# The experts' down projection of a token tower: three products summed in one 192-column result

### Which function is being tuned?

```python
h = tok(x)                       # keep 87 of 125 tokens in each of 128 sequences, D = 192
h = h + attn(layernorm(h))       # 12 heads of 64
x = layernorm(h)                 # the experts read this
def _expert(x, gw, uw, dw):      # gw, uw: 192 x 384; dw: 384 x 192
    return silu(x @ gw) * (x @ uw) @ dw
shared_out = _expert(x, shared_gate, shared_up, shared_down)
out_e = ...                      # the same for each of 3 routed experts
combined = einsum('ebsh,bse->bsh', out_e, combine_w)   # top 2 of 3
return h + shared_out + combined
```

### What was edited?

All three products (high x high, high x low, low x high) go into one result of 192 columns, as nine matmuls of 192 columns each. The product of `h_lo` with 64 columns of the low weights, which the 256-column matmuls also held, is gone. `acc` is half as wide, VectorE combines 192 columns (for expert 0 in one instruction and not two), and GpSimd's last addition, with its semaphore `total`, is gone.

```diff
-        acc = sb("acc", [TT, NT, 2 * D])
+        acc = sb("acc", [TT, NT, D])
...
             def store(g):
-                wait_apart(sp, S["total"], g, 1, 1, S["passed_s"])
+                wait_apart(sp, S["comb"], g, CS, CS, S["passed_s"])
...
             def down(g, n):
-                dst = ps[0:TT, GU0 + n % 4, 0:2 * D]
-                order = [(h_hi, 0), (h_lo, 0), (h_lo, 1), (h_hi, 1), (h_lo, 2), (h_hi, 2)]
-                for k, (hs, c) in enumerate(order):
-                    cols = 2 * D if hs is h_hi else 256
-                    last = mm(dst[:, 0:cols], hs[:, e * IC + c, TT * t:TT * (t + 1)], w_down[:, e, c, 0:cols],
-                              start=(k == 0), stop=(k == 5))
+                dst = ps[0:TT, GU0 + n % 4, 0:D]
+                for c in range(IC):
+                    for hs, part in ((h_lo, 0), (h_hi, 1), (h_hi, 0)):
+                        last = mm(dst, hs[:, e * IC + c, TT * t:TT * (t + 1)], w_down[:, e, c, D * part:D * (part + 1)],
+                                  start=(c == 0 and hs is h_lo), stop=(c == IC - 1 and hs is h_hi and part == 0))
...
             def combine(g, n):
-                bk = ps[0:TT, GU0 + n % 4, 0:2 * D]
+                bk = ps[0:TT, GU0 + n % 4, 0:D]
                 a = acc[:, t, :]
                 if e == 0:
-                    v.tensor_tensor(a[:, 0:D], bk[:, 0:D], h2[:, t, :], ALU.add)
-                    v.tensor_copy(a[:, D:2 * D], bk[:, D:2 * D]).then_inc(S["comb"], 1)
+                    v.tensor_tensor(a, bk, h2[:, t, :], ALU.add).then_inc(S["comb"], 1)
...
-            def total(g):
-
-                wait(pool, S["comb"], g, CS, CS)
-                q.tensor_tensor(acc[:, :, 0:D], acc[:, :, 0:D], acc[:, :, D:2 * D], ALU.add).then_inc(S["total"], 1)
```

More of the change, by code:

```diff
@@ L197, in audio_tower_kernel @@
             s_pe snmx sexp srec pnm t_pe pte pv_pe oev_a oev_d wo_pe h2s
-            yt_pe yev_a yev_d gate_pe up_pe tanhs silus hts h_his h_los dn_pe comb total
+            yt_pe yev_a yev_d gate_pe up_pe tanhs silus hts h_his h_los dn_pe comb
             passed_d passed_p passed_s
@@ L282, in store @@
                     sp.dma_start(dst.rearrange("(t q) d -> q t d", t=NT)[lo:hi],
-                                 acc[lo:hi, :, 0:D]).then_inc(S["st_out"], 16)
+                                 acc[lo:hi, :, :]).then_inc(S["st_out"], 16)
             def align_v(g):
@@ L1199, in step @@
                     score_rstd(g + 2)
-                if ffn:
-                    total(g + -1)
                 if attn:
```

### Where does the old version spend its time?

How to read it: one execution, slowest core, us unless ns; L and a number is a source line. 1 busy time by engine, 2 the same in 40 slices (tenths; PEclk the granted TensorE clock), 3 DMA queues, 4 the chain that set the end, 5 groups by cost and what they waited for, 6 DMA issues and landing times.

```text
span 2339.6 us, 60251 instructions
## 1 busy us (share of the span) xinstructions
PE 2217.9 (95%) x18752; PEld 2096.4 (90%) x18752; DVE 1793.6 (77%) x5454; ACT 1342.4 (57%) x5147; POOL 902.6 (39%) x1317
## 2 busy tenths in 40 slices
PE   3699999999999999999999999999999999999997
PEld 3599999999999899999999999989999999999997
DVE  4477777877788777777877777877777877787765
ACT  2565555665555665555665555665555665555662
POOL 2443334343334343334343334343334343334333
PEclk9599999999999999999999999999999999999999
DMA  4211110011110011110011110011110011110000
GB/s 112 73 31 36 35 29 21 18 34 34 34 30 22 17 34 34 34 29 18 20 34 34 34 29 21 17 34 34 34 29 21 18 34 34 34 30 22 16 20 10
DMA packets 60804, 72.27 MB, mean 31 GB/s; under 512 B 14820, under 2 KB 46820, under 8 KB 60760
## 3 DMA queue, kind: packets, MB, share of 16 engines
q1 hardware_dynamic: 51544, 63.02, 9.9%
q0 software_dynamic: 9216, 8.69, 1.5%
HBM read 28.78 MB, written 8.55 MB: 16 GB/s over the span
## 4 chain that ended last, share of the span: by engine, by line
PE 56%; issue 13%; POOL 11%; DVE 9%; ACT 8%; DMA 1%; POOLq 0%; DVEq 0%; SPq 0%; ACTq 0%
PE ps L493 14%; PE ps L403 13%; PE ps L509 8%; PE ps L406 7%; ACT p L624 6%; PE ps L475 4%; POOL h L1107 4%; POOL h_lo L1165 3%; DVE nmx L843 3%; PE ps L365 3%; PE ps L452 2%; DVE xn L818 2%; PE ps L427 1%; PE ps L435 1%; ACT pT L631 1%
## 5 line engine op out<-in xcount | busy, mean ns | idle before, releaser
L1165 POOL TENSOR_TENSOR h_lo<-th,h_hi 128x348 fp32r<-128x348 f32 x384 | 365.9, 970 | 483.0 <-ACT h_hi L643 482.1
L624 ACT ACTIVATE p<-ps,nmx 87x87 f32<-87x87 f32 x1536 | 488.8, 337 | 36.6 <-DVE nmx L843 36.5
L475 PE MATMUL ps<-yT,w_hi 128*128 128x348 f32 x1536 | 494.7, 323 | 0.0
L475 PE MATMUL ps<-yT,w_rest 128*128 128x348 f32 x1536 | 370.0, 322 | 0.0
L493 PE MATMUL ps<-w_down,h_hi 128*116 128x384 f32 x1152 | 336.0, 345 | 0.0
L624 ACT ACTIVATION_READ_ACCUMULATOR p<-ps,nmx 87x1 f32 x1536 | 322.3, 210 | 0.0
L475 PE MATMUL ps<-yT,w_lo 128*128 128x348 f32 x768 | 278.8, 363 | 21.3 <-DVE th L865 16.5
L475 PEld LDWEIGHTS ps<-yT,w_hi 128*128 128x128 f32 x1536 | 291.3, 190 | 0.0
L1107 POOL DMA_INDIRECT h<-in_x_dram,idx x96 | 126.3, 1316 | 372.3 <-issue 330.1
L475 PEld LDWEIGHTS ps<-yT,w_rest 128*128 128x128 f32 x1536 | 269.1, 189 | 0.0
L493 PE MATMUL ps<-w_down,h_lo 128*116 128x256 f32 x1152 | 260.7, 280 | 0.0
(11 more groups left out here) (121 smaller groups left out, 4832.0 us busy)
## 6 DMA issues: line engine op xcount, KB each, us to landing
v<-vt SPq DMA_DIRECT2D x64, 240.0 KB
xt<-in_x_dram SPq DMA_DIRECT2D x32, 336.0 KB
v<-vt SPq DMA_DIRECT2D x64, 144.0 KB
out_dram<-acc SPq DMA_DIRECT2D x32, 252.0 KB
v<-vt SPq DMA_DIRECT2D x64, 48.0 KB
v<-vt SPq DMA_DIRECT2D x64, 39.0 KB
v<-vt SPq DMA_DIRECT2D x64, 30.0 KB
h<-in_x_dram,idx POOLq DMA_INDIRECT x96, 4.0
```

The costliest lines, as they stand in the source:

```text
L475: last = mm(dst, w[:, c0:c0 + 128], yT[:, xk, :], start=(k == 0), stop=(k == 4))
L624: af(p[:, u % 2, b, :], ps[0:KEEP, u % 2, b * KEEP:(b + 1) * KEEP], ACT.Exp, scale=-1.0, bias=nmx[:, u // 2 % 2, u % 2, b:b + 1], accum_ou ...
L1165: q.tensor_tensor(h_lo[:, c, :], th[:, c % 4, :], h_hi[:, c, :].bitcast(F32), ALU.subtract).then_inc(S["h_los"], 1)
```

### How long did it take before?

| | |
|---|---|
| median of 3 runs | 2338.66 us |
| the profiled execution: its own time | 2341.6 us |
| its span in the profile | 2339.6 us |
| granted TensorE clock, mean | 0.986 |
| PE busy (matmuls) | 2217.9 us, 95% |
| PEld busy (weight loads) | 2096.4 us, 90% |
| DVE busy | 1793.6 us, 77% |
| ACT busy | 1342.4 us, 57% |
| POOL busy | 902.6 us, 39% |
| chain that ended last, by engine | PE 56%, issue 13%, POOL 11%, DVE 9%, ACT 8%, DMA 1% |
| PE ps L493 (the down projection), share of that chain | 14% |

### What was predicted before the run?

TensorE was taken to bound the kernel in the down projection. From 2338.7 us, 17 us for its matmuls and 4 us for VectorE and GpSimd were subtracted, giving about 2318 us, range 2300 to 3130.

### What happened to the run time?

The edit hardly moved the run time (+0.39%).

After the change the median is 2347.93 us (2346.8 to 2351.25, six runs) against 2339.13 us (2338.63 to 2340.83, six runs) before: a ratio of 1.0039, 95% interval 1.0026 to 1.0052. The kernel became slower by 8.8 us, 0.4%. The profiled execution took 2347.75 us, its span is 2346.0 us.

The account below looks back on a forecast made before the run.

Parts of the forecast that it names:

- two heaps: The two places in the predicted range where the kernel time was expected: one near 2318 us, one near 3115 us.
- TensorE bounds the kernel there: In the down projection TensorE runs matmul behind matmul, 48 in 7.21 us, and is busy 95% of the span.
- 192 streamed columns fewer give back 84 ns a result: Down projection: 1728 columns stream for a result, not 1920; at 0.44 ns a column this saves 84 ns.
- three more matmuls cost 10 ns each beyond their columns: Down projection: nine matmuls replace six for each result, adding 10 ns each beyond streaming, 30 ns.
- net gain of 54 ns a result: Down projection on TensorE: fewer columns less three more matmuls, 21 us over 384 results, taken as 17.
- VectorE and GpSimd add about 4 us: Off TensorE: most of 5.3 us waiting for combines goes, and GpSimd's 1401 ns addition behind the last group; about 4 us.
- the prediction's own terms, 5.3 and 1.4 us: TensorE's total wait for VectorE's combines, 5.3 us, and GpSimd's addition of 1401 ns, counted once behind the last group.
- The strongest way to the other side: Down projection: 192-column F32R matmuls lose the single fast pass, about 780 us more, near 3115 us; slower overall had 0.45.
- The milder form: Down projection: weight loads of 107 ns put a floor under short matmuls; nine take 963 ns, 24 us more; no separate chance.
- the prediction's own 901 ns: TensorE's time for one down projection result before the change, from 48 matmuls in 7.21 us, six a result.

### Why was the prediction wrong?

The forecast was 2318 us, faster by 0.9%; measured were 2347.93 us against 2339.13, slower by 0.4%. The time lies in the wide range of 2300 to 3130 us, but between its two heaps, and on the other side of the forecast. The prediction gave 0.45 to a slower kernel, but to a mechanism that did not come about, so that the kernel did become slower is luck for it.

**The main cause.** After the change a result takes nine matmuls, and each waits for a load of its own: the hidden activations of 116 tokens, 116 weight columns. That sets 101.5 ns for each (72 in 7.31 us), whether it streams 192 columns or 128. Before, a matmul streamed 256 or 384 columns and the next load was hidden behind it; six took about 878 ns when nothing stalled, by the starts of their loads in the timeline, 146 ns each. Nine at 101.5 ns take 914 ns, 36 ns x 384 results = 14 us more. Against that stand 5.3 us of stalls for VectorE's combines, which ended. The sum, near 8.5 us, fits the measured 8.8, whose interval is 6 to 12 us. The runs give the first term a second time: against the kernel before, the kernel with VectorE's and GpSimd's half alone is at 0.9985 and the one with both at 1.0039, so nine matmuls in place of six cost 0.54%, near 12.6 us; by the chain of waits it is 10.99 us a step against 1.78 + 1.78 + 7.04 = 10.60 us with that half alone, 0.39 us x 32 = 12.5 us.

**Step by step.**

- *TensorE bounds the kernel there.* Right. The down projection of a step grew by 0.21 us, 6.7 us over 32 groups, and the span by 6.4 us.
- *192 streamed columns fewer give back 84 ns a result, three more matmuls cost 10 ns each beyond their columns, 30 ns.* This is the step that failed. The 10 ns beyond the columns were read from matmuls whose stream covered the next load, and were carried to a width where it does not. With the streamed columns cut further, from 192 to 128, the distance stayed at 101 ns and the kernel at 2346.7 us: the 192-column matmuls were not paying for their columns at all. With the weight columns cut from 116 to 96 instead, it fell to 89 ns and the kernel took 2303.5 us. In place of the net gain of 54 ns a result stands a loss of 13 ns in the long block (901 to 914 ns), 18 ns over all twelve results of a step, and 36 ns where the kernel before did not stall.
- *VectorE and GpSimd add about 4 us.* Right in size for the old pace of TensorE, though the prediction's own terms, 5.3 and 1.4 us, make 6.7 and it does not say why it took 4; in the new kernel no gain on top shows. With their half of the change alone the kernel took 2336.88 us against 2340.75, 3.9 us less (interval 1 to 6). With TensorE's half alone, nine matmuls into two separate sums, it took 2348.34 us, ratio 1.0037, the same as with both within some 3 us of noise. The slower matmuls had already taken away the stalls that the narrower combines were to remove, and GpSimd's last addition, 1.4 us, is too small to show in that noise.
- *The strongest way to the other side, 192 columns falling out of the fast pass, near 3115 us.* It did not come about: a 192-column matmul is one record of 263 ns, and they follow each other in 101.5 ns. No row stood behind a chance of 0.45 on a slower kernel.
- *The milder form, a floor from the weight load at 107 ns, 24 us more.* This was the mechanism, named and then left out of the sum and of both heaps. No run shows the 107 ns; with 116 weight columns the floor is 101.5 ns. Nine matmuls then take 914 ns and not 963: from the prediction's own 901 ns that is 5 us more and not 24, from the 878 ns without stalls it is 14 us, and the stalls that end take a third of these back.

The Trainium skill, page "TensorE: Matmul & The Clock Gate", section "LDWEIGHTS (loading the stationary operand)", gives a load as its columns divided by 1.2, in ns: an estimate from it is 96.7 ns for 116 columns and 80 ns for 96. Measured distances where the load decides are 101.5 and 85 ns, both 5 ns above it, and the slope between them, 16.5 ns for 20 columns, agrees. It is the distance that agrees: the record of a single load lasts longer, 182 ns with 116 weight columns, and overlaps the next. The same page, section "Back-to-back issue gap", says that the spacing in a stream of loads and matmuls is set by both; the runs with 128 streamed columns agree, with 101 ns at 116 weight columns and 85 ns at 96.

That the load decides is shown by the pair of cuts: a third of the streamed columns less changed nothing, 20 of the 116 weight columns less took 44 us off. Each of these is a single run, and 44 us is far outside the spread of up to 6 us that the repeated kernels show. A wait for the sum in the same result columns is excluded: two separate sums gave the same 7.31 us. Why the gap of 5 ns above the load is there stays open.

**What could have been had.** Keeping six matmuls and streaming 192 columns only in the three of `h_lo` brought the kernel to 2328.4 us against 2338.98, ratio 0.9957. A narrower matmul helped there, because the number of matmuls did not rise. A result fell from 877 to 832 ns, 15 ns for each of the three, as far as the floor of 101.5 ns lets it. Part of the gain was lost again, as the wait for the wide combines rose from 5.3 to 14.9 us.

### What carries over to other kernels?

Where every matmul loads its own weights, as here, price a matmul by the larger of two times, its stream and a load, before you count columns. Splitting a wide matmul into narrower ones with the same weights loads these again, and costs time as soon as a stream gets shorter than a load: here at 192 columns with 116 weight columns. Don't read a fixed cost per matmul from wide ones and carry it to narrow ones. And a gain that consists of stalls of the limiting engine must not be added to a change that slows that engine: the slower engine no longer has these stalls, so they are won only once.

### What did the runs show of the hardware?

- Matmuls of F32R type that each load 116 weight columns follow each other in 101.5 ns with 192 streamed columns, 101 ns with 128. With 96 weight columns it is 89 ns with 192 streamed and 85 ns with 128. All this in blocks with a granted clock of 1.00, the upper level of 2.4 GHz.
- An F32R matmul of 192 or 128 columns is still one record (263 and 265 ns by median with 116 weight columns), while a plain float32 product of 192 columns is two records, 325 ns in all.
- The duration of a record says little here: 263 ns with 192 columns and 265 ns with 128, at a distance of 101 ns. The distance between starts, taken from a long block, is what adds up.
- The floor isn't one rule for all: in the kernel before, nine float32 transposes that load 128 columns took 0.90 us in the chain, 100 ns each, where an estimate from the slope above gives 111 ns for 128 columns. No run here shows what makes the difference.
